# A transformer layer in float16 halves: context and h2 rows turned by transposing transfers, projections moved inside the second FF product, score groups respaced

## The diff under test

Context and h2 rows of tiles 0 to 2 are no longer turned on TensorE. ScalarE writes the high part and VectorE the low part of the rows into a new SBUF tile `row_parts` (128 x 2 x 512 float16), and SyncE issues one transposing transfer from it into `h2_all`. There is one such tile, so a row job waits for the transfer of the one before. The two dense banks now alternate between F and W jobs, and the 12 W jobs of a tile stand behind the first 10 F jobs of the next tile instead of between two products. Output rows and attention rows share the tile `att`, so each waits for the other's use of it. Score groups: only one stands in front of the first hidden product, and the steps of attention hold one each but for step 10.

```diff
-FEED_AT = {0: S(0, 1), 1: S(2, 3), 2: S(4, 5), 3: S(6), 4: [("G", 0)] + S(7), ...
+FEED_AT = {0: S(0), 1: S(1, 2), 2: S(3, 4), 3: S(5, 6), 4: [("G", 0)] + S(7), ...
-STEP_USES = {s: S(25 + s) for s in range(3, 19)}
-STEP_USES.update({1: S(24, 25), 2: S(26, 27), 20: [("G", 3)]})
-STEP_USES[5].append(("G", 2))
+STEP_USES = {s: S(23 + s) for s in range(1, 10)}
+STEP_USES.update({s: S(24 + s) for s in range(11, 20)})
+STEP_USES.update({10: S(33, 34), 21: [("G", 3)]})
+STEP_USES[7].append(("G", 2))
...
+GUARD_SPLIT = {5: 2, 20: 3}
...
-_jobs = [(kind, t, n) for t in range(TT) for kind, count in (("F", F_MMS), ("W", W_MMS if t < TT - 1 else 0))
-         for n in range(count)]
+W_AFTER = 10
+_w_jobs = [[]] + [[("W", t, n) for n in range(W_MMS)] for t in range(TT - 1)]
+_f_jobs = [[("F", t, n) for n in range(F_MMS)] for t in range(TT)]
+_jobs = [job for fs, ws in zip(_f_jobs, _w_jobs) for job in fs[:W_AFTER] + ws + fs[W_AFTER:]]
...
-NORMS = {("h2", 0): (16, 18, 20), ("h2", 1): (27, 28, 30), ("h2", 2): (40, 42, 44)}
+NORMS = {("h2", t): (e + 2, e + 4, e + 5) for e, t in W_EVAC.items()}
...
+ROW_AT = {8: ("ctx", 0), 17: ("ctx", 1), 22: ("h2", 0), 32: ("ctx", 2), 36: ("h2", 1), 45: ("h2", 2)}
...
+            def row_turn(i, job):                                    # SyncE
+                kind, t = job
+                sp.wait_ge(rows_low, row_count(i, job))
+                sp.dma_start_transpose(h2_all[:].rearrange("p s k t -> p (s k) t")[:, :, t * P:(t + 1) * P],
+                                       row_parts[:].rearrange("p s c -> p (s c)")).then_inc(turned(i, job)[0], 16)
...
+                    if s - 1 in ROW_AT and ROW_AT[s - 1] != ROW_JOBS[-1]:
+                        row_turn(i, ROW_AT[s - 1])
...
                 if i > 1:
                     rows_out(i - 1, TT - 1)
+                row_turn(i - 1, ROW_JOBS[-1])
                 stack_parts(i, 1)
...
+            def row_high(i, job):                                    # ScalarE, at step s
+                kind, t = job
+                if kind == "ctx":
+                    act.wait_ge(ctx_ready, VP * (TT * i + t + 1))
+                else:
+                    act.wait_ge(h2_ready, TT * i + t + 1)
+                n = ROW_JOBS.index(job)
+                if n or i:
+                    act.wait_ge(*turned(i if n else i - 1, ROW_JOBS[n - 1]))
+                rows = ctx_rows if kind == "ctx" else x1
+                act.activation(row_parts[:, 0], rows[:], ACT.Copy).then_inc(rows_high, 1)
...
+            def row_low(i, job):                                     # VectorE, at step s + 1
+                dve.wait_ge(rows_high, row_count(i, job))
+                rows = ctx_rows if job[0] == "ctx" else x1
+                dve.tensor_tensor(row_parts[:, 1], rows[:], row_parts[:, 0], ALU.subtract).then_inc(rows_low, 1)
...
+        def ff_bank(t):
+            return dense_ps[(t + 1) % 2]
+        def w_bank(i, t):
+            return ff_bank(t) if i else dense_ps[0]
...
             def output(i, t, n, ps):                                 # TensorE
                 if n == 0:
-                    pe.wait_ge(side_low, side(i + (t == TT - 1), ("ctx", t)) + 1 + (...))
+                    if t == TT - 1:
+                        pe.wait_ge(side_low, side(i + 1, ("ctx", t)) + 1)
+                    else:
+                        pe.wait_ge(*turned(i, ("ctx", t)))
...
-                    for job in SIDE[s]:
...
-                        side_turn(i, job, side_ps)
...
             def attention_rows(i, t, ps):                            # VectorE
                 dve.wait_ge(wo_filled, TT * i + t + 1)
+                if i:
+                    dve.wait_ge(stored, 16 * (TT * (i - 1) + t + 2))
...
             def output_rows(f, t):
                 dve.wait_ge(f2_filled, TT * f + t + 1)
-                dve.wait_ge(base_ready, TT * (f + 1))
+                dve.wait_ge(base_ready, TT * (f + 1) + (t if f + 1 < B else 0))
                 dve.wait_ge(stored, 16 * (TT * f + t + 1))
-                dve.scalar_tensor_tensor(out_sb[:], ff_ps[:], gate_before, base[:, t], ALU.mult,
+                dve.scalar_tensor_tensor(att[:], ff_bank(t)[:], gate_before, base[:, t], ALU.mult,
                                          ALU.add).then_inc(out_ready, 1)
```

More of the change, by code:

```diff
@@ L63, in S @@
     return [("S", g) for g in groups]
-FEED_AT = {0: S(0, 1), 1: S(2, 3), 2: S(4, 5), 3: S(6), 4: [("G", 0)] + S(7), 5: S(8, 9), 6: S(10), 7: S(11, 12), 8: S(13),
+FEED_AT = {0: S(0), 1: S(1, 2), 2: S(3, 4), 3: S(5, 6), 4: [("G", 0)] + S(7), 5: S(8, 9), 6: S(10), 7: S(11, 12), 8: S(13),
            9: S(14), 10: [("G", 1)] + S(15), 11: S(16), 12: S(17, 18), 13: S(19), 14: S(20, 21), 15: S(22, 23)}
 FEED_USES = [u for j in sorted(FEED_AT) for u in FEED_AT[j]]
-STEP_USES = {s: S(25 + s) for s in range(3, 19)}
-STEP_USES.update({1: S(24, 25), 2: S(26, 27), 20: [("G", 3)]})
-STEP_USES[5].append(("G", 2))
+STEP_USES = {s: S(23 + s) for s in range(1, 10)}
+STEP_USES.update({s: S(24 + s) for s in range(11, 20)})
+STEP_USES.update({10: S(33, 34), 21: [("G", 3)]})
+STEP_USES[7].append(("G", 2))
 USES = FEED_USES + [u for s in sorted(STEP_USES) for u in STEP_USES[s]]
@@ L99 @@
 assert all(s >= PART_LAST[part] + 4 for s, part in CTX_EVAC.items())
-CTX_AT = {0: 9, 1: 18, 2: 32}
-_jobs = [(kind, t, n) for t in range(TT) for kind, count in (("F", F_MMS), ("W", W_MMS if t < TT - 1 else 0))
-         for n in range(count)]
+W_AFTER = 10
+_w_jobs = [[]] + [[("W", t, n) for n in range(W_MMS)] for t in range(TT - 1)]
+_f_jobs = [[("F", t, n) for n in range(F_MMS)] for t in range(TT)]
+_jobs = [job for fs, ws in zip(_f_jobs, _w_jobs) for job in fs[:W_AFTER] + ws + fs[W_AFTER:]]
 _units = [("Q", u, n) for u in range(EARLY) for n in range(UNIT_MMS)]
@@ L118 @@
 UNIT_EVAC = {step_of("Q", u) + 1: u for u in range(EARLY)}
-W_DONE = [sum(e < s for e in W_EVAC) for s in range(STEPS)]
-_W_STEPS = [s for s in range(STEPS) if any(x[0] == "W" for x in FILLERS[s])]
-NORMS = {("h2", 0): (16, 18, 20), ("h2", 1): (27, 28, 30), ("h2", 2): (40, 42, 44)}
+NORMS = {("h2", t): (e + 2, e + 4, e + 5) for e, t in W_EVAC.items()}
 Z_TAIL_STATS, Z_TAIL_NORM = {10: 0}, {11: 0}
@@ L129 @@
 BASE_AT = {at[2]: t for (kind, t), at in NORMS.items() if kind == "h2"}
[L130 to L141, removed]
+ROW_AT = {8: ("ctx", 0), 17: ("ctx", 1), 22: ("h2", 0), 32: ("ctx", 2), 36: ("h2", 1), 45: ("h2", 2)}
+ROW_JOBS = [ROW_AT[s] for s in sorted(ROW_AT)]
+W_START = {t: min(s for s in range(STEPS) if any(x[:2] == ("W", t) for x in FILLERS[s])) for t in range(TT - 1)}
+for _s, (_kind, _t) in ROW_AT.items():
+    if _kind == "ctx":
+        assert max(s for s, x in CTX_EVAC.items() if x == (_t, VP - 1)) < _s and _s + 4 <= W_START[_t]
+    else:
+        assert NORMS["h2", _t][1] < _s and all(t != _t + 1 or _s + 1 < e for e, t in W_EVAC.items())
+for _e, _t in F_EVAC.items():
+    assert _t in (0, TT) or max(s for s, t in BASE_AT.items() if t == _t - 1) < _e < min(
+        [e for e, t in W_EVAC.items() if t == _t] + [STEPS + 3]) - 2
 assert all(f < w for f, w in zip(F_EVAC, W_EVAC))
@@ L152, with row_count @@
 SQUARE_1 = {5: 2, 7: 3, 9: 0, 11: 1}
[L153 to L158, removed]
+_ORDER = [("ctx", TT - 1), ("h2", TT - 1)]
 def side(i, job):
     return len(_ORDER) * i + (TT - 2) + _ORDER.index(job)
+def row_count(i, job):
+    return len(ROW_JOBS) * i + ROW_JOBS.index(job) + 1
 def z_count(i, t):
@@ L219, in build @@
         z_hi, z_lo = z_all[:, 0], z_all[:, 1]
-        h2_hi, h2_lo = sb("h2_hi", [P, DK, T], F16), sb("h2_lo", [P, DK, T], F16)
+        h2_all = sb("h2_all", [P, 2, DK, T], F16)
+        h2_hi, h2_lo = h2_all[:, 0], h2_all[:, 1]
         v_all = sb("v_all", [P, TT, NH, VW], F16)
@@ L229, in build @@
         x1 = sb("x1", [P, C])
-        out_sb = sb("out_sb", [P, C])
+        row_parts = sb("row_parts", [P, 2, C], F16)
         bo_row, b2_row = sb("bo_row", [P, C]), sb("b2_row", [P, C])
@@ L236, in build @@
         ident = sb("ident", [P, P])
-        ones = out_sb[:, 0:P]
+        ones = w2_lo[:, FJ - 1, C // 2:].bitcast(F32)
         bv_wide = att[:].rearrange("p (k n) -> p k n", k=DK)
@@ L250, in build @@
         bs_qk = sb("bs_qk", [P, 2, DK])
-        setup = out_sb[:, P:]
+        setup = h2_all[:, 0, 0, T - P:T].bitcast(F32)
         sq_w = setup[:, 0:16].rearrange("p (m k) -> p m k", m=4)
@@ L266, in build @@
         dense_ps = [bank("dense0"), bank("dense1")]
-        side_ps, ff_ps = dense_ps
+        ff_ps = dense_ps[1]
         cols_in, x_first = sem("cols_in"), [sem("x_first0"), sem("x_first1")]
@@ L291, in build @@
         side_filled, side_high, side_low = sem("side_filled"), sem("side_high"), sem("side_low")
+        rows_high, rows_low = sem("rows_high"), sem("rows_low")
+        ctx_turned, h2_turned = sem("ctx_turned"), sem("h2_turned")
         p_filled, p_high, p_low = sem("p_filled"), sem("p_high"), sem("p_low")
@@ L307, in hidden_bank, with turned @@
             return trans_ps[1] if j == FJ - 1 else dense_ps[j % 2]
```

(66 more changed lines are left out.)

## The computation

```python
def _L0_cond_ref(x, gate_score, Wq, bq, ..., beta2):   # 16 items, T = 512, C = 512, 16 heads of 32, FF 2048
    h = layernorm(x, gamma1, beta1)
    Q, K, V = heads(h @ Wq + bq), heads(h @ Wk + bk), heads(h @ Wv + bv)
    scores = jnp.where(causal, jnp.einsum('bhqd,bhkd->bhqk', Q, K) / np.sqrt(D_HEAD), -jnp.inf)
    ctx = jnp.einsum('bhqk,bhkd->bhqd', jax.nn.softmax(scores, axis=-1), V)
    x1 = x + (rows(ctx) @ Wo + bo)
    h2 = layernorm(x1, gamma2, beta2)
    ff = jax.nn.gelu(h2 @ W1 + b1, approximate=False) @ W2 + b2
    return x + gate_score[:, None, None] * (x1 + ff - x)
```

## Baseline

| | before |
|---|---|
| median of 3 | 2737.17 us |
| profiled execution | 2740.75 us, span 2739.0 us |
| PE (TensorE matmul) busy | 2626.4 us, 96%, 19262 instructions |
| PEld (weight load) busy | 1428.2 us, 52% |
| DVE (VectorE) busy | 1931.7 us, 71%, 4271 instructions |
| ACT (ScalarE) busy | 1410.9 us, 52%, 2339 instructions |
| POOL (GpSimd) busy | 648.9 us, 24% |
| chain that ended last | PE 85%, DVE 9%, ACT 2%, issue 2% |

### Profiler output for the unedited kernel

The page is one execution under the profiler, slowest core; times in us unless marked ns, Lnnn a source line. Parts: engine busy times, 40 slices in busy tenths (PEclk is TensorE's granted clock), DMA queues, the critical chain, the costliest instruction groups (busy, mean ns, idle before and its releaser), DMA issues.

```text
span 2739.0 us, 50572 instructions
## 1 busy us (share of the span) xinstructions
PE 2626.4 (96%) x19262; PEld 1428.2 (52%) x19262; DVE 1931.7 (71%) x4271; ACT 1410.9 (52%) x2339; POOL 648.9 (24%) x1310
## 2 busy tenths in 40 slices
PE   8768999999999999999999999999999999999989
PEld 5644555545555554555545455554555555455544
DVE  4677768677685877768587776867778686776852
ACT  4374654637365462645546364563736556373641
POOL 2232221313222131312213132221313213132220
PEclk9579999999999999999999999999999999999999
DMA  5302121120312113030210303112030211203000
GB/s 178 88 29 64 31 67 35 39 63 17 78 32 62 32 32 73 22 78 25 69 33 25 78 25 73 30 50 52 25 78 25 70 32 45 57 25 70 25 16 16
DMA packets 209537, 134.38 MB, mean 49 GB/s; under 512 B 86928, under 2 KB 179088, under 8 KB 208784
## 3 DMA queue, kind: packets, MB, share of 16 engines
q1 hardware_dynamic: 207168, 130.10, 18.9%
q10 hardware_dynamic: 2128, 1.06, 0.2%
HBM read 46.69 MB, written 16.78 MB: 23 GB/s over the span
## 4 chain that ended last, share of the span: by engine, by line
PE 85%; DVE 9%; ACT 2%; issue 2%; POOL 1%; DMA 0%; SPq 0%; POOLq 0%; ACTq 0%; DVEq 0%
PE dense L825 23%; PE dense L839 19%; PE score L795 17%; PE dense L852 5%; PE trans L745 4%; PE value L912 3%; PE score L884 3%; DVE pt_lo L1037 2%; DVE score L1156 2%; PE score L890 2%; PE trans L852 2%; PE trans L825 2%; PE value L914 1%; PE dense L726 1%; PE score L895 1%
## 5 line engine op out<-in xcount | busy, mean ns | idle before, releaser
L620 ACT ACTIVATE probs<-trans,small 128x512 f32<-128x512 f32 (+1 forms) x704 | 518.3, 738 | 361.4 <-PE trans L745 310.9
L1037 DVE TENSOR_TENSOR pt_lo<-probs,pt_hi 128x512 f16<-128x512 f32 (+1 forms) x704 | 491.4, 700 | 237.4 <-PE value L914 196.3
L839 PE MATMUL dense<-w_hi,g_all 128*128 128x512 f16 x2048 | 650.0, 380 | 2.5 <-DVE out_sb L1188 2.5
L496 POOL TENSOR_SCALAR_AFFINE_SELECT probs<-probs 128x128 f32<-128x128 f32 (+2 forms) x704 | 292.2, 416 | 1049.6 <-ACT probs L620 1047.4
L610 ACT ACTIVATE probs<-dense,b,small 128x512 f32<-128x512 f32 x240 | 186.5, 777 | 488.5 <-PE dense L825 488.5
L572 ACT ACTIVATE pt_hi<-probs 128x512 f16<-128x512 f32 (+1 forms) x704 | 408.8, 581 | 18.6 <-POOL probs L496 11.6
L839 PE MATMUL dense<-w_lo,g_all 128*128 128x512 f16 x1024 | 388.5, 379 | 0.0
L825 PE MATMUL dense<-h_hi,w_hi 128*128 128x512 f16 x960 | 365.0, 380 | 1.4 <-DVE h_lo L1024 1.4
L825 PE MATMUL dense<-h_lo,w_hi 128*128 128x512 f16 x960 | 364.9, 380 | 0.0
L825 PE MATMUL dense<-h_hi,w_lo 128*128 128x512 f16 x960 | 364.8, 380 | 0.0
L1156 DVE CUSTOM_DVE_ANT_0 score<-score,mask_wide 128x512 f32<-128x512 f32 (+1 forms) x512 | 317.5, 633 | 43.2 <-PE score L884 41.5
(11 more groups left out here) (185 smaller groups left out, 3969.7 us busy)
## 6 DMA issues: line engine op xcount, KB each, us to landing
stacks<-g_all SPq DMA_DIRECT2D x360, 128.0 KB, 2.4
xn<-in_x SPq DMA_DIRECT2D x64, 256.0 KB, 2.9
out<-out_sb SPq DMA_DIRECT2D x64, 256.0 KB, 2.0
base<-in_x SPq DMA_DIRECT2D x60, 256.0 KB, 2.9
g_all<-in_L_cond_W SPq DMA_DIRECT2D x4, 2048.0 KB, 10.8
stacks<-w_hi SPq DMA_DIRECT2D x24, 128.0 KB, 2.3
stacks<-max_rows SPq DMA_DIRECT2D x128, 4.0 KB, 1.8
base<-in_x ACTq DMA_DIRECT2D x2, 512.0 KB, 5.3
```

Of the source, the lines that this page charges most:

```text
L496: pool.affine_select(out=own, in_=own, compare_op=ALU.is_ge, fill=0.0, base=0, pattern=[[0, heads], [1, P]], channel_multiplier=-1).then_i ...
L620: act.activation(probs[:, g % 3, 0:width], trans_ps[g % 2][:, 0:width], ACT.Exp, bias=log_p, scale=exp_scale).then_inc(exp_done, 1)
L839: mm = pe.matmul(ff_ps[:], gsrc[:, j, t * P:(t + 1) * P], wsrc[:, j], start=(n == 0), stop=(n == F_MMS - 1))
L1037: dve.tensor_tensor(pt_lo[:, g % 2, 0:width], probs[:, g % 3, 0:width], pt_hi[:, g % 3, 0:width], ALU.subtract).then_inc(p_low, 1)
```

## Measured

New time over old: 0.9782, so faster.

| | before | after |
|---|---|---|
| median | 2737.47 us (2735.8 to 2737.82, 4 runs) | 2677.68 us (2677.15 to 2678.12, 4 runs) |
| ratio | | 0.9782, 95% interval 0.9767 to 0.9798 |
| span of the profiled execution | 2739.0 us | 2675.4 us |

A forecast was written before the change was run, and what follows sets the result against it. The prediction took TensorE to bound the kernel, busy for 96% of the span. Turns and their waits (49 us), value projection (12) and row maxima (7) summed to 68 us, taken as 60 off: 2677 us, range 2655 to 2705.

The forecast's parts named there:

- A turn costs 0.44 us: TensorE's stream: 96 turns of four float32 transposes leave, 0.44 us each between starts, 42 us off.
- The turns waited 7 us in total for their rows: In front of the turns on TensorE: waits of 5.5 and 1.9 us for their rows go, 7 us off.
- The transfers are hidden: Row copy to first projection: transfer lands in 3.1 us, projection follows four steps of about 2.1 us later.
- The rival: SyncE's queue delivers context turns late; three projections per item stall 2 us each, 96 us, about 2765 us; slower: 0.06.
- The wait for the value projection gives 12 us: Second score group of a tile, no longer right behind the value projection: 12 of 16.0 us of wait go.
- VectorE and ScalarE make as many copies as before and have room: Row copies: same number as before, from SBUF rather than PSUM, with room on both engines; no time given.
- A third of the waits for row maxima goes, 7 us: Start of attention: two doubled steps vanish, one other appears; perhaps a third of 22.5 us goes, 7 us.
- 8 us come back as short waits: Score rows, as steps get shorter: some of the 68 us returns as short waits, leaving 60 us off.
- Products no longer wait for their output rows, since the banks alternate: Dense products: alternating banks mean no product waits for its output rows; no size given.
- The parts of the gain add up: Whole kernel: gains from the turns, their waits, the value projection and the row maxima were summed to 68 us.

The follow-up runs named there:

- The respacing alone: The kernel before with only the new places of the score groups and guard rows; turns, banks and projections as before: 2724.29 us, ratio 0.9951.

## Afterwards

### Why the prediction was right in its time and wrong in several of its terms

The forecast was 2677 us, range 2655 to 2705; the kernel took 2677.68 us against 2737.47 us. The main cause of the gain is that six turns per item, four float32 transposes each, left the instruction stream of TensorE, the engine that bounds the kernel: 0.44 us between starts for each, 96 x 0.44 = 42 us. The rest is the difference of waits taken away and waits that came back.

- *A turn costs 0.44 us, read from the distance between starts and not from its busy time of 0.62 us.* Right. With every turn done twice, the eight transposes took 0.87 us and the steps that hold them grew by 0.43 to 0.44 us each wherever nothing else was waited for; the kernel grew by 30.9 us and not by 42, because the longer stream filled 0.6 us of waits per item. The Trainium skill, "TensorE: Matmul & The Clock Gate", Part 4: PE-mode transpose, gives some 275 ns for a 128 x 128 bfloat16 transpose within a kernel. The records of the float32 ones here have a similar mean of 276 to 281 ns, but four follow one another in 0.44 us, 0.11 us each, and it is this that the stream pays.
- *The turns waited 7 us in total for their rows.* Right as far as printed, and a little short: in every item the turn in step 32 of attention's 47 waited 0.3 us for its rows, and 0.17 us of it lay behind the record of the matmul in front, where no idle time is counted. Nearly all the waits with a named releaser were in the first and the last item.
- *The transfers are hidden.* Right: TensorE waited 0.3 us for one in the whole kernel, with 3.1 us to landing. The room was smaller than forecast: the four steps between the first copy and its projection take 1.74 to 1.96 us each, not 2.1, and with the transfer issued at 1093.07 us and the projection begun at 1097.80 us some 1.6 us were to spare. The rival, a late delivery that stalls three projections per item by 2 us, did not come about.
- *The wait for the value projection gives 12 us.* It gave 14.3 us (16.0 to 1.7).
- *VectorE and ScalarE make as many copies as before and have room.* Right in the count (VectorE has 4271 instructions both times, and is 71% and then 72% busy), but the busy share did not say where a copy delays a read that TensorE waits for; what it cost is told below.
- *A third of the waits for row maxima goes, 7 us.* This step failed. Nearly all of it went: over the score groups of one head, 28.2 us before and 2.9 us after. In a steady item these waits stood in the first steps of attention alone, 0.20 and 0.18 us in front of the two score groups of step 2 and 1.09 us in front of that of step 3, just where the doubled groups were spread. Where these waits lie in the item was not looked up before the term was sized.
- *8 us come back as short waits.* This step failed too, and it covered the one before. About 35 us came back: 20.5 us in front of the guard products, which turn the row maxima of a tile for the softmax (9.9 to 30.4), 6.2 us in front of the transposed scores, in step 2 above all (1.1 to 7.3), and 8.7 us for the low halves of the probabilities, all in the first item (17.1 to 25.8). The two misses, 18 us too little on the gain and 27 us too little on the loss, cancel in large part. With 2 us more from the value projection, and some 5 us of waits that were not in the sum (2.5 us for output rows, 0.17 us hidden per item), the total came out right. That the time was met to within 1 us is therefore in part luck.
- *Products no longer wait for their output rows, since the banks alternate.* Right, and small: 2.5 us before, none after, all in the products behind the last item.
- *The parts of the gain add up.* This was taken for granted and is wrong. The respacing alone took 13.2 us off the kernel before (2724.29 us). The kernel with all of the change but the respacing took 2705.02 us, 32.5 us off. Together they give 59.8 us, 14 more than the sum. In the steady items of the traces it is 0.6 us per item, 10 us in 16, in two places. The larger one is the first projection: beside the old turns the respacing makes it wait for its turned rows, 0.31 us as printed, with its step 0.43 us longer, and neither is there in the kernel after. The smaller one is the last guard product: without the respacing, the removal of the turns raises its wait by 1.16 us per item (0.22 to 1.38), and with the respacing by 1.02 us (none to 1.02). Where the other 4 us lie is open; the runs of either kernel spread over some 3 us.

What set the largest wait that came back in the kernel after was tested by itself. There VectorE reads the last score group of an item behind the low half of a row copy and the row statistics; GpSimd needs that read for the guard columns, and TensorE needs these. With the row copies of context tile 1 one step later, the low half behind the read, the read began 1.25 us after TensorE began the group and not 1.94 us, the wait fell from 1.02 to 0.27 us per item and the kernel took 2669.58 us, 8.1 us less than with the change as made. This order does not explain every such wait: with all of the change but the respacing the read stood ahead of the copy already, and the wait was 1.38 us.

Two of the waits that came back were not tried by an experiment of their own. The 0.45 us in front of the transposed scores of step 2 can be read in the timeline after:

```profile
1076.64 1.28 ACT L661 ACT_TABLE_LOAD   x1
...
1077.94 1.44 ACT L661 ACTIVATE probs<-trans,small 128x512 f32<-128x512 f32 x2
...
1078.77 0.40 PE L789 MATMUL trans<-stacks 98*128 98x128 f16 x4 [0.45 <-ACT probs L661]
```

ScalarE goes from the Gelu to the exponentials, loads a table for 1.28 us, and TensorE needs the first exponential done before it writes that bank again. Before, two score groups and their waits stood in the way of TensorE and covered the load; that is read from the two timelines. The Trainium skill, "ScalarE: Activation LUTs", section What ACT_TABLE_LOAD costs, gives about 1283 ns for the load itself, as here. The 0.58 us in front of the guard product of tile 2 stands directly behind a score group in the same step, and its releaser is VectorE's read of the group before; that reading is from the record of waits only.

### What to carry to other kernels

Price an instruction that leaves a full engine by the distance between the starts around it, and then ask at each place what the engine will meet sooner: here 0.44 us held at five of the six turns of an item (the sixth gave 0.76 us, with its wait), and a good part of it came back a few steps later as a wait for another engine. Before sizing a term of waits, look where in the period they lie; a total over the kernel does not say which part of the change will reach them. On an engine with room to spare, a copy can still stand ahead of a read that the bounding engine waits for; to place it behind that read, one step later, was worth 8.1 us here.

### What the runs showed of the hardware

A float32 transpose of 128 x 128 takes 0.11 us in the stream of TensorE at full granted clock (4 in 0.44 us, 8 in 0.87 us), though its record lasts 276 to 281 ns. A matmul's record of 0.38 us against 0.21 us between starts can hide a wait of up to about 0.17 us wholly and shorten a longer one: of 0.3 us that one turn waited in every item, 0.13 us were left as idle time. And 96 more transposing transfers of 128 x 1024 float16, which took the packets' share of the hardware queue from 18.9% to 24.6% of 16 engines' span, left the time to landing of the other transfers where it was (2.4 us for the stacks, 2.9 us for the rows of x). The 96 added ones landed after 3.0 to 4.7 us, 3.1 us in the median.
